# Queries and keys of a latent attention projected for four heads at once, placed by DMA, and heads worked in pairs

## The diff under test

Four heads are projected at once, each operation on all 128 partitions: `qA` gives the two rope halves of four heads' queries side by side in one PSUM pair, `qB` their other parts, `kA`, `kB`, `kC` the two halves and the nope part of their keys. The rotated and split rows lie in SBUF (`QS`, `KS`), and DMAs on SyncE's queue (`qp`, `kp`) bring them into each pair's tiles. Scores, maxima, weights, denominators and output projection are now worked for two heads at a time; the two heads, and no longer the even and odd key tiles, take the two halves of the output rows. The selected branch's scores take split operands in place of fp32 ones. The order of the steps is written out. One clip in the later layers compares with a tile in place of a constant.

```diff
-            (wq[:, :, 0:QK], ins["w_q"]), (K["cs"][0:ROPE], ins["cos_slots"]),
+            *[(wq[:, g, n, :].rearrange("l (r d) -> l r d", d=HALF), ins["w_q"][:, 4 * g:4 * g + 4, HALF * n:HALF * (n + 1)]) for g in range(QUADS) for n in range(3)],
+            *[(K["cs"][HALF * r:HALF * (r + 1)], ins["cos_slots"][0:HALF]) for r in range(4)],
...
+            for n in range(3):
+                pool.wait_ge(S("wkh"), n + 1)
+                pool.tensor_tensor(by_head(K["wkl"], n), part_of(wk, n), by_head(K["wkh"], n).bitcast(F32), ALU.subtract).then_inc(S("wkl"), 1)
...
-SLOT = [
-    (-1, "b2t", 1), (1, "kh"), (-1, "W 2"), (0, "S 1", 0), (2, "q", 1), (-1, "W 3"), (0, "S 2", 0), (2, "qh"), (2, "qr"), (1, "mx 0 0", 2),
-    (1, "mx 0 2", 0), (0, "S 3", 2), (2, "ql"), (-1, "den", 0), (1, "mx 0 1", 2), (0, "S 4", 1), (-1, "fin"), (0, "b2s", 0), (1, "mx 1 2", 2),
-    (0, "W 0"), (1, "mx 1 1", 0), (0, "S 5", 2), (-1, "b2p"), (1, "mx 1 0", 1), (0, "b2m", 0), (2, "k", 2), (1, "mt", 0), (0, "S 6", 1), (0, "W 1"),
-    (-2, "wp"), (2, "kr"), (0, "S 7", 1), (1, "S 0", 0), (2, "kl"),
-]
...
+NPR = 6
+X1, X2, NOPES, LATENTS = range(4)
+ORDER = """
+qp.0 kA.0:1 kB.0:2 ynT.0:0 kt.0 kh.0 imp.0:2 top.0.0 qA.0:2 qt.0 qh.0 qB.0:0 top.0.1 ql.0 top.0.2 qBl.0 top.0.3 wvo.0:0 kept.0.0 kCl.0 kept.0.1 kl.0
+kC.0:2 mx.0.1.0.0:0 rank.0:1 kp.0 gate.0:0 mx.0.1.0.2:2 qp.1 sel.0:1 gate2.0 mx.0.1.0.1:0 wps.0 selv.0:1 selr.0 selk.0:2 selw.0:0 mx.0.0.0.1:2
+mx.0.1.1.2:0 mx.0.0.1.2:1 mx.0.1.1.0:0 mx.0.0.0.2:2 mx.0.0.1.0:0 mx.0.0.0.0:1 mx.0.0.1.1:0 mx.0.1.1.1:2 mt.0:2 qA.1:1 qB.1:0 qBl.1 S.0.0.0:2 S.0.0.1:1
+S.0.1.0:2 S.0.1.1:0 mx.1.0.0.1:1 S.0.2.0:2 W.0.0 kp.1 S.0.2.1:0 S.0.3.0:2 S.0.3.1:1 mx.1.1.0.1:0 mx.1.0.0.0:2 kA.1:1 W.0.1 mx.1.0.1.2:2 S.0.4.0:0
+W.0.2 W.0.3 mx.1.1.1.2:1 mx.1.0.0.2:2 kCl.1 kC.1:0 S.0.4.1:1 S.0.5.0:2 S.0.5.1:1 S.0.6.0:2 qt.1 mx.1.1.1.1:0 mx.1.1.0.2:1 S.0.6.1:2 qh.1 mx.1.1.1.0:0
...
-                add((op, head) + tuple(int(a) for a in args), *pair)
+    for text in ORDER.split():
+        name, _, pair = text.partition(":")
+        op, *args = name.split(".")
+        done.append((op,) + tuple(int(a) for a in args))
+        if pair:
+            pair_of[done[-1]] = int(pair)
...
+        KS = [sb(f"ks{s}", [P, 2, T], F32R) for s in range(3)]
+        QS = sb("qs", [P, 4, 2, NQ], F32R)
+        mneg = sb("mneg", [P, 4 * QT])
+        mT = sb("mT", [4 * QT, P], F32R)
+        prs = sb("prs", [P, NPR, 2, NQ])
+        psum = [sb(f"psum{n}", [P, 2, 2, NQ]) for n in range(2)]
...
+        def wait_placed(eng, name, dmas, g):
+
+            if g:
+                for b in range(2):
+                    eng.wait_ge(S(f"{name}_placed{b}"), 16 * dmas * g)
...
+                b, g, c = u % 2, u // 2, u % 2
+                if op in ("qp", "kp"):
...
+                    elif u >= 2:
+
+                        wait_filled(sp, "S", u - 2, KT - 1, 1)
+                        wait_filled(sp, "b2s", u - 2)
+                if op == "qp":
+                    if c == 0:
+                        sp.wait_ge(S("q_hi"), g + 1)
+                        sp.wait_ge(S("q_lo"), g + 1)
+                        sp.wait_ge(S("q2_hi"), g + 1)
+                        wait_read(sp, "qB", g)
+                    for e in range(2):
+                        r = 2 * c + e
+                        src = QS[32 * r:32 * r + 32].bitcast(F32)
+                        for s in (X1, X2):
+                            for a in range(2):
+                                sp.dma_start(qp[b][32 * s:32 * s + 32, e, a].bitcast(F32), src[:, s]).then_inc(S(f"q_placed{b}"), 16)
+                        for s, a in ((NOPES, 1), (LATENTS, 0)):
+                            sp.dma_start(qp[b][ROPE:QK, e, a].bitcast(F32), src[:, s]).then_inc(S(f"q_placed{b}"), 16)
...
+                elif op == "kp":
...
+                    for e in range(2):
+                        r = 2 * c + e
+                        for s in (X1, X2, NOPES):
+                            sp.dma_start(kp[b][32 * s:32 * s + 32, e].bitcast(F32), KS[s][32 * r:32 * r + 32].bitcast(F32)).then_inc(S(f"k_placed{b}"), 16)
+                elif op == "mt":
+                    wait_read(sp, "mt", u)
+                    for e in range(2):
+                        for a in range(2):
+                            n = QT * (2 * e + a)
+                            sp.dma_start(qp[b][QK:QK + 1, e, a, HI, :].bitcast(F32).rearrange("x (j p) -> x j p", p=P),
+                                         mT[n:n + QT, :].bitcast(F32)).then_inc(S(f"maxrows{b}"), 16)
...
-                if op == "q":
-                    pe.matmul(A[:, 0, 0:NQ], wq[:, u, :], K["nqT"][:], start=True, stop=True).then_inc(full[k], 1)
-                elif op == "k":
-                    w = slice(QK * u, QK * u + P)
+                if op in ("qA", "qB"):
+                    for o in range(2):
+                        part = (NOPES, LATENTS)[o] if op == "qB" else (X1, X2)[o]
+                        mm = pe.matmul(A[:, o, 0:NQ], wq[:, u, part, :], K["nqT"][:], start=True, stop=True)
+                    mm.then_inc(full[k], 1)
+                elif op in ("kA", "kB", "kC"):
+                    wh, wl = (K[n][:, u, "ABC".index(op[1]), :] for n in ("wkh", "wkl"))
                     for c in range(2):
                         keys = slice(BANK * c, BANK * (c + 1))
-                        pe.matmul(A[:, c, :], K["wkh"][:, w], K["yTl"][:, keys], start=True, stop=False)
-                        pe.matmul(A[:, c, :], K["wkl"][:, w], K["yTh"][:, keys], start=False, stop=False)
-                        mm = pe.matmul(A[:, c, :], K["wkh"][:, w], K["yTh"][:, keys], start=False, stop=True)
+                        pe.matmul(A[:, c, :], wh, K["yTl"][:, keys], start=True, stop=False)
+                        pe.matmul(A[:, c, :], wl, K["yTh"][:, keys], start=False, stop=False)
+                        mm = pe.matmul(A[:, c, :], wh, K["yTh"][:, keys], start=False, stop=True)
                     mm.then_inc(full[k], 1)
...
-                    pe.wait_ge(S("qH_done"), 3 * (u + 1))
+                    pe.wait_ge(S(f"q_placed{b}"), 16 * Q_DMAS * (u // 2 + 1))
...
+                        pe.wait_ge(S(f"k_placed{b}"), 16 * K_DMAS * (u // 2 + 1))
+                    q = qp[b][0:QK, e, a, HI, P * j:P * (j + 1)]
+                    keys = kp[b][0:QK, e, HI, :] if a else kH1[0:QK, :]
...
-                        pe.matmul(o, kH[a][b][0:QK, keys], qL[a][b][:, lo:], start=True, stop=False)
-                        pe.matmul(o, kL[a][b][:, keys], qH[a][b][0:QK, lo:], start=False, stop=False)
-                        mm = pe.matmul(o, kH[a][b][:, keys], qH[a][b][:, lo:], start=False, stop=True)
+                        kh, kl = (kp[b][:, e, HI, keys], kp[b][0:QK, e, LO, keys]) if a else (kH1[:, keys], kL1[:, keys])
+                        qh, ql = qp[b][:, e, a, HI, lo:], qp[b][0:QK, e, a, LO, lo:]
+                        pe.matmul(o, kh[0:QK], ql, start=True, stop=False)
+                        pe.matmul(o, kl, qh[0:QK], start=False, stop=False)
+                        mm = pe.matmul(o, kh, qh, start=False, stop=True)
...
+                    for e in range(2):
+                        h = 2 * u + e
+                        for a, lhsT in enumerate((K["cN"][:, i, :], K["V"][:, i, VD * h:VD * (h + 1)])):
                             row = 64 * e + 32 * a
-                            mm = pe.matmul(ps[row:row + 32, OUT, lo:NQ], lhsT, pr[(KT * u + i) % NPR][:, a, lo:], start=(m == 0), stop=(m == KT // 2 - 1))
+                            mm = pe.matmul(ps[row:row + 32, OUT, lo:NQ], lhsT, prs[:, nth(u, i, e) % NPR, a, lo:], start=(i == 0), stop=(i == KT - 1))
...
-                    pe.wait_ge(S("summed"), SUMS * (u + 1))
-                    for g in range(4):
-                        mm = pe.matmul(A[32 * g:32 * g + 32, 0, SKIP:NQ], ones[:], psum[u % 2][:, g % 2, SKIP:], start=True, stop=True)
+                    for e in range(2):
+                        pe.wait_ge(S(f"summed{e}"), (KT - 1) * (u + 1))
+                    for e in range(2):
+                        for a in range(2):
+                            row = 64 * e + 32 * a
+                            mm = pe.matmul(A[row:row + 32, 0, SKIP:NQ], ones[:], psum[b][:, e, a, SKIP:], start=True, stop=True)
...
+                        mm = pe.matmul(ps[:, ACC, P * j:P * (j + 1)], tO[b][:, P * j:P * (j + 1)], wp[:, u, :], start=False,
+                                       stop=(u == PAIRS - 1 and j == QT - 1))
...
-                    for r in range(4):
-                        h = 4 * u + r
-                        mm = pe.matmul(A[32 * r:32 * r + 32, 0, 0:NQ], K2[:, h, :], qx[h % NQX][:], start=True, stop=True)
+                        pe.wait_ge(S("k2_low"), 1)
+                    pe.wait_ge(S(f"q_placed{b}"), 16 * Q_DMAS * (u // 2 + 1))
+                    for n, (k2, hl) in enumerate(((K2H, LO), (K2L, HI), (K2H, HI))):
+                        for e in range(2):
```

(113 more changed lines are left out.)

301 lines of the change are left out of this document (149 added, 152 removed), and 7 rows, old and new, of the table RAMP.

## The program it belongs to

```python
# attention: x (2, 1024, 128), 16 heads, nope 32, rope 64, value width 32, 32 selected tokens
nq = rms(x @ w_cq)                                 # latent queries, 96 wide
q = concat([nq @ w_dq_nope, rope(nq @ w_dq_rope)])         # 96 per head
ckv = rms(x @ w_ckv)
k1 = concat([ckv @ w_dk_nope, rope(x @ w_krope / 16)])     # branch 1, rope part shared by the heads
ks, vs = sel @ w_selk, sel @ w_selv                        # branch 2, sel: top 32 tokens of x @ w_imp
kw, vw = x @ w_wink, x @ w_winv                            # branch 3; rope on ks and kw
a1, a2, a3 = attn(q, k1, v1, causal), attn(q, ks, vs), attn(q, kw, vw, causal)
out = (g0 * a1 + g1 * a2 + g2 * a3) @ w_proj               # g = softmax(mean over tokens of x @ w_gate)
# then two layers of window attention and a gated feed-forward
# rope(x): x1, x2 = halves of x;  concat([x1 * c - x2 * s, x1 * s + x2 * c])
```

## The kernel as it stood

| what | us |
|---|---|
| time, median of 3 runs (lowest, highest) | 555.5 (555.07, 556.9) |
| the profiled execution, span of its slowest core (spans of all eight: 548.8 to 554.1) | 554.1 |
| TensorE busy | 455.2 (82%) |
| VectorE busy | 414.5 (75%) |
| ScalarE busy | 260.5 (47%) |
| GpSimd busy | 228.3 (41%) |
| TensorE busy from 280 to 350 us | 63.94 of 70 |
| VectorE busy from 280 to 350 us | 56.78 of 70 |
| one head's key projection, six matmuls, from its first start (245.63) to the next group's (247.13) | 1.50 |
| granted clock, 30 to 70 / 70 to 140 / 280 to 350 us | 0.65 / 0.76 / 1.00 of full |

### One profiled run, no edit

One profiled execution on the slowest core, in us unless ns is written; L12 is line 12 of the kernel. 1 busy time (PEld: TensorE's weight loads), 2 busy tenths in 40 slices (PEclk: granted clock), 3 DMA queues, 4 the chain that ended last, 5 costly groups with the idle time before them and its releaser, 6 DMA issues. The chain is left out here.

```text
span 554.1 us, 8098 instructions; the slowest of 8 cores (548.8 to 554.1 us)
## 1 busy us (share of the span) xinstructions
PE 455.2 (82%) x2709; PEld 315.6 (57%) x2709; DVE 414.5 (75%) x765; ACT 260.5 (47%) x551; POOL 228.3 (41%) x217
## 2 busy tenths in 40 slices
PE   1955189879898998989998989998998866888786
PEld 1532068756566665756655756665656533575376
DVE  6648977687888887778778788788753059977985
ACT  2564102344534534345355345354443435877974
POOL 1400000436555553555554555645563766012201
PEclk9977555799999997999999999999998977999999
DMA  7900000000000000006000000000000012000200
GB/s 183 233 32 1 0 0 1 0 2 0 2 0 1 1 1 2 20 1 202 6 1 5 7 0 6 6 1 5 2 5 5 1 48 49 1 1 1 49 1 14
DMA packets 14219, 12.44 MB, mean 22 GB/s; under 512 B 4726, under 2 KB 11904, under 8 KB 14116
## 3 DMA queue, kind: packets, MB, share of 16 engines
q1 hardware_dynamic: 12980, 11.35, 8.1%
q10 hardware_dynamic: 1200, 0.59, 0.4%
HBM read 10.38 MB, written 0.20 MB: 19 GB/s over the span
## 5 line engine op out<-in xcount | busy, mean ns | idle before, releaser
L789 POOL TENSOR_TENSOR psum<-psum,pr 128x712 f32<-128x712 f32 (+1 forms) x96 | 141.4, 1473 | 52.6 <-ACT pr L727 47.9
L727 ACT ACTIVATE pr<-ps 128x712 f32<-128x712 f32 (+2 forms) x128 | 88.9, 695 | 144.3 <-PE ps L587 144.1
L832 DVE TENSOR_REDUCE mneg<-ps 128x1 f32<-128x896 f32 (+2 forms) x96 | 103.2, 1089 | 35.3 <-PE ps L569 34.6
L786 POOL TENSOR_TENSOR psum<-pr 128x712 f32<-128x712 f32 x16 | 27.4, 1712 | 116.7 <-ACT pr L727 116.7
L585 PE MATMUL ps<-qL,kH 96*128 96x356 f32 (+1 forms) x128 | 51.1, 399 | 12.3 <-ACT pr L727 7.3
L603 PE MATMUL ps<-pr,cN 128*32 128x356 f32 (+2 forms) x256 | 48.7, 444 | 1.5 <-POOL pr L780 0.9
L603 PE MATMUL ps<-pr,V 128*32 128x356 f32 (+2 forms) x256 | 48.8, 445 | 0.0
L585 PEld LDWEIGHTS ps<-qL,kH 96*128 96x128 f32 x128 | 24.9, 194 | 38.6 <-ACT pr L727 24.7
L780 POOL TENSOR_SCALAR_AFFINE_SELECT pr<-pr 128x256 f32<-128x256 f32 (+1 forms) x48 | 19.0, 395 | 57.9 <-ACT pr L727 57.8
L587 PE MATMUL ps<-qH,kHw 98*128 98x356 f32 (+1 forms) x128 | 41.2, 322 | 0.0
L587 PE MATMUL ps<-qH,kH 98*128 98x356 f32 (+1 forms) x128 | 41.2, 322 | 0.0
(11 more groups left out here) (269 smaller groups left out, 1063.2 us busy)
## 6 DMA issues: line engine op xcount, KB each, us to landing
wqkv<-in_w_qkv SPq DMA_DIRECT2D x1, 1536.0 KB
f_vO<-f_vN SPq DMA_DIRECT2D x10, 128.0 KB, 2.3
wk<-in_w_wink SPq DMA_DIRECT2D x1, 768.0 KB, 8.0
wselk<-in_w_selk SPq DMA_DIRECT2D x1, 768.0 KB, 5.9
w<-in_w SPq DMA_DIRECT2D x1, 682.0 KB
wq<-in_w_q SPq DMA_DIRECT2D x1, 576.0 KB, 11.0
x<-in_x SPq DMA_DIRECT2D x2, 256.0 KB, 5.2
x<-in_x ACTq DMA_DIRECT2D x2, 256.0 KB, 8.3
```

Of the source, the lines that this page charges most:

```text
L727: act.activation(pr[(KT * u + i) % NPR][:, :, lo:], pair(k)[:, :, lo:NQ], ACT.Exp).then_inc(free[k], 1)
L786: pool.tensor_tensor(psum[u % 2][:, :, lo:], pr[KT * u % NPR][:, :, lo:], tile[:, :, lo:], ALU.add).then_inc(S("summed"), 1)
L789: pool.tensor_tensor(psum[u % 2][:, :, lo:], psum[u % 2][:, :, lo:], tile[:, :, lo:], ALU.add).then_inc(S("summed"), 1)
L832: dve.tensor_reduce(mneg[:, QT * a + j:QT * a + j + 1], pair(k)[:, :, 0:w], AX.XY, ALU.max, negate=True).then_inc(free[k], 1)
```

## Timing with the edit

The kernel after takes 508.0 us (median of six runs, 506.65 to 513.35), beside 555.3 us for the kernel before on the same chip. In some executions of some of the kernels the cores of one die show a lower clock and the time is a few per cent longer; the ratios here leave those out.

A forecast was written before the change was run, and what follows sets the result against it. The prediction took TensorE as the bound through the heads: 555.5 us, less 13 us of waits and 14 us of TensorE's own work, with the ramp even, gives about 529 us; range 512 to 547 us.

The forecast's parts named there:

- VectorE's work falls by 96 us: Heads, per four heads: VectorE's projection operations for keys and queries fall from 39.8 to about 16 us, 96 us less work.
- VectorE isn't the bound, so its relief pays only through pairs that come free earlier, for half of 27 us of waits, 13 us: Heads: PSUM pairs given up after two operations, not held for a whole rotation, remove 13 of TensorE's 27 us of waits.
- TensorE's own work falls by 14 us: TensorE: key projections 6 us less, denominators 6, output projections about 7; selected branch's split scores add about 5; net 14 less.
- The ramp comes out even: Before the first scores: six more maxima (6.5 us) and the DMAs' landing, against one head's chain less; no net change.
- The strongest way to lose: placement DMAs and the front load leave TensorE idle by 10 us a group: Ramp and each new group of four heads: TensorE idles some 10 us at each of four groups, giving 565 us.

## Review

### Why the forecast had the direction right and the size wrong

The main cause of the 47 us, as far as the runs show one, is VectorE's relief: alone it brings 23 us, about half. VectorE has 92 us less to do (busy 322.2 for 414.5 us). In the kernel before, with the rotation cut to one of its four operations (VectorE busy 329.3 us) and with the order and all matmuls kept, the time fell by 23 us: 14 us in the heads and 6 us in the ramp of the execution that was profiled. In the kernel after, the relief is a condition of the whole gain: with 84 reductions put back, each behind a maximum and none of them holding a PSUM pair (VectorE busy 401.1 us), the time was 1.003 of the kernel before.

The other half is not taken apart by a run, and the last result doesn't credit it to VectorE. With the reductions put back TensorE waited 31.2 us for maxima in the heads, where it was 9.0 us in the kernel before, and 0.2 us for exponentials, where it was 19.5 us. So it lost as much time in another place, and the waits for exponentials, the larger part of those that the change removed (19.5 to 0.7 us), stayed away. VectorE's relief alone left 14.7 us of them. ScalarE has 35 us less to do too (busy 225.1 for 260.5 us), but its exponentials didn't start earlier (0.12 us behind their last matmul before and after, in the median). What TensorE waited for was a free pair. Projections kept pairs for 69 us per four heads before and for 21 us after, and the order of the steps is new; which of the two removed these waits isn't shown.

Point by point:

- *VectorE's work falls by 96 us.* It fell by 92 us. The rule behind it, that an operation's price goes by its columns and not by its partitions, held: 1218 ns on 128 partitions, 1216 ns on 32. What the sum left out is that the operations with both operands in SBUF took 1.51 to 1.55 us in the mean and not 1.22 us.
- *VectorE isn't the bound, so its relief pays only through pairs that come free earlier, for half of 27 us of waits, 13 us.* This is the step that failed. VectorE's relief pays without earlier pairs: with the rotation cut in the kernel before, pairs were held nearly as long (9.0 for 9.5 us for keys, 7.1 for 7.6 us for queries), and 23 us went.

  From 280 to 350 us TensorE was 91% busy and VectorE 81%, and the forecast took the lower share for room. Both engines walk one list in order, and each maximum that comes late stops TensorE even while VectorE's mean is below full.

  The size of the term was wrong as well. Of the waits for exponentials and maxima not half went but nearly all, 28.5 to 1.6 us in the heads, while 8.1 us for DMAs came new. The waits counted (27 us) were also less than the idle time of TensorE in the heads, which was 37.9 us and fell by 18.5 us. And the steps that had waited started slowly: the opening matmul of a step of scores fell from 427 to 332 ns in the median, and scores, maxima and weights, whose matmuls didn't change in number, took about 12 us less over the heads and the ramp (17.8 us less in the heads, 5.6 us more maxima in the ramp); the opening matmuls of scores make up some 3.5 us of it.

  The pairs aren't without a price either: with 75 reductions put back ahead of the release instead of behind it, the kernel lost 16 us on top of the 66 us that they cost behind it, for some 70 us for which pairs were held longer. The change took away about 190 us of such time, so the pairs may be worth much of the other half; no run measures it without the load.
- *TensorE's own work falls by 14 us.* The lengths came out: keys 6.4 us over ramp and heads, denominators 7.1 us, output projections 6.0 us, and 7.0 us more for the selected branch, 12.5 us net; the selected branch was put at 5 us. But length isn't worth: with the denominators and a third of the key projections done twice, 9.5 us more in the trace, the kernel took 507.6 us, no more than without. The pauses left on TensorE took the added matmuls in part (idle 19.4 to 14.8 us), and TensorE was at its lower clock level for 1.3 us of the heads and not 13.7 us. So the 14 us of this term can't be counted as time, and what the removed matmuls bought by themselves isn't shown.
- *The ramp comes out even.* The first scores start 9.4 us later (105.3 for 95.9 us), since twelve maxima and the projections of four heads are ahead of them. The work that moved there is missing later, so this isn't a loss of 9.4 us in the sum, but the forecast named the wrong place.
- *The strongest way to lose: placement DMAs and the front load leave TensorE idle by 10 us a group.* It didn't come. TensorE waited 0.5 us for placed queries from 70 to 400 us, and 4.5 us once in the ramp; the 7.3 us that it waited for DMAs were for the row maxima, a transfer that was there before, though it wasn't waited for then.

The clock doesn't explain the gain: in the heads TensorE was at its lower level (1.2 of 2.4 GHz) for 12.3 us before and 13.7 us after. It does multiply losses: the lower level lasted 58.7 us with VectorE's load spread, 72.9 us with it in bursts, 105.0 us with the bursts ahead of the release. Behind one burst of five reductions TensorE stood for 3.84 us and then took 0.50 us for a matmul that takes 0.33 us. The Trainium skill has, in "TensorE: Matmul & The Clock Gate", Part 1, the slow clock as the default state, and activity as what lifts it. This case's traces agree as far as they go: the level fell behind such pauses, and rose when added matmuls filled some of them.

The order of the steps is a condition that the forecast didn't price. With the same operations in a plain regular order the kernel took 586 us, 75 us more than the kernel after, with 19.7 us of waits for the DMA of the maxima alone. And in the kernel before, three operations of each rotation replaced by reductions of the same widths, a few steps further back in VectorE's order, cost 59 us at equal load, with pairs held about as long and the lower clock level for 111.9 us of the heads. How much of the 47 us belongs to the new order as against the old one stays open: relief alone gave 23 us there, TensorE's shorter work is 12.5 us long at most, and order and pairs were not measured by themselves.

### What to carry to other kernels

When several engines walk one list in order, an engine at 80% isn't free: look at which waits of the busiest engine end with it, and price relief by all idle time of the busiest engine and by the slow first instruction behind each wait, not by the named waits alone. Operations on few partitions cost as much as on 128, so do four heads at once and let DMAs place the rows. Before counting removed matmuls as time, put them back once: here 9.5 us of them were free. And read from the trace whether an edit did what it was for: three edits here were to free the keys' pairs 3.7 us earlier and freed them 0.5 us earlier at most, because the releasing operation waited for another engine.

### What the runs showed that was not expected

VectorE operations that read two operands in SBUF are stretched by GpSimd. In the kernel after, over the whole run:

```profile
L895 DVE TENSOR_TENSOR ks<-ps,cs 128x1024 f32<-128x1024 f32 x16 | 18.7, 1218 | 9.7 <-PE ps L610 9.6
L901 DVE TENSOR_TENSOR ks<-ks 128x1024 f32<-128x1024 f32 x8 | 12.1, 1553 | 0.3
L905 DVE TENSOR_TENSOR ks<-ks 128x1024 fp32r<-128x1024 f32 x8 | 11.8, 1513 | 0.0
L881 DVE TENSOR_TENSOR qs<-qs 128x384 f32<-128x384 f32 x8 | 7.3, 950 | 0.1
```

And the view of one of these lines (duration minimum, median, maximum):

```profile
L901 DVE TENSOR_TENSOR ks<-ks x8: 1209/1221/2731, 42.4 to 280.6; 128x1024 f32<-128x1024 f32 x8
```

With one operand in PSUM the product takes 1211 to 1225 ns; with both in SBUF it took 1209 ns at best and 2731 ns at worst, and the one over 384 columns 950 ns in the mean where products of that width took about 0.55 us before the change. Over all eight cores, the operations of L901 and L905 that no GpSimd instruction overlapped took 1208 to 1226 ns (80 of them), and the 48 others up to 2750 ns. In the run that put such products into the kernel before, a GpSimd sum beside one took 2.48 us for its usual 1.71 us. The reductions with one operand in SBUF stayed at 1204 to 1214 ns. The Trainium skill has the mechanism in "SBUF — State Buffer", "SBUF: two separate sides": VectorE and GpSimd share a port pair, and an instruction with two SBUF inputs and a GpSimd instruction that reads SBUF lock each other out. By that an estimate of the longest duration is one product and one sum in a row, 1.2 and 1.7 us, 2.9 us; the traces' longest, 2.75 us, lies just under it.
